# Attention heads on eight cores: in each slot TensorE multiplies the turned blocks of the slot before with the values, and only then turns two new blocks

## The chip, the cores and the metric

The kernel runs on the 8 cores of one Trainium2 chip, each core with one of the 8 graphs of the batch. A time is the device time, in microseconds (us), of the slowest core. Engines are called as the profile calls them: PE is TensorE (PEld its weight loads), DVE VectorE, ACT ScalarE, POOL GpSimd, SP SyncE.

## What is computed

Four graph layers follow one another, each added to its input and normalised. The change lies in the second one, which runs eight attention heads over 1024 nodes and then an output layer of the same form:

```python
def gat_layer(x, graph, W, b):
    h = x @ W
    s = jnp.einsum('bnd,bmd->bnm', h, h) * graph
    s = jnp.where(s == 0.0, NEG_INF, s)
    a = jax.nn.softmax(s, axis=2)
    return jnp.einsum('bnm,bmd->bnd', a, h) + b
heads = jax.vmap(lambda W, b: gat_layer(flow_x, graph, W, b))(Wh, bh)
```

Here x is 1024 x 64 on each core, there are 8 heads of width 128, and the graph is a 1024 x 1024 mask.

## The kernel before

`heads()` works through the eight heads in **slots**. A slot handles one tile of 128 rows of the scores of one head: slot s belongs to head u = s // 8 and row tile i = s % 8, 64 slots in all and ten more in which the last work runs out. Every engine has its own loop over the slots, written out in program order; semaphores tie the loops together, and each engine takes its instructions in that order.

For one slot the work passes through the engines like this:

- **Scores, S(s).** PE, L884: four matmuls into one of two score buffers `S_ps`.
- **Mask and row maximum.** DVE, L1082: one operation over 128 x 1024.
- **Exponentials.** ACT, L991: 128 x 1024 into the buffer `P` of the chunk. Four slots make a chunk c of 512 rows; a chunk has eight blocks j of 128 columns, and a block is 128 columns of all four row tiles.
- **Turning, T(s).** PE, L896: two blocks, n = 2s-10 and 2s-9, of four transposes each, into one of three banks `T_ps`. Before a block the loop waits (`t_free`) until what used its bank three places earlier has been read. This and the next two steps are five slots behind the scores.
- **High half.** ACT, L982: `PTh` is the turned block, rounded. **Low half.** DVE, L1087: `PTl` is the turned block minus `PTh`; it counts `pt_lo` up.
- **Values, AV(s).** PE, L907: for the two blocks turned one slot ago, 2s-12 and 2s-11, one matmul with `PTh` and one with `PTl` each, added up over the eight blocks of a chunk in the one bank `O_ps`. Each block waits for its `pt_lo`. The first block of a chunk also waits for `att_done`, since it begins to overwrite `O_ps`.
- **Take.** DVE, L1056, once in four slots (s % 4 == 1, from s = 9): `att` is `O_ps` of a finished chunk times the reciprocal row sums. It stands in DVE's order between the low halves of the slot's two blocks; for the last two chunks it is L1053.

Once in four slots each, PE has two further matmuls at the end of a slot: z (L917, s % 4 == 0) and h2 (L950, s % 4 == 3), which use the `T_ps` banks too. They, the take's helpers on ACT (L977) and POOL (L1028 to L1037) and DVE's addition L1075 turn `att` into the input of the output layer.

Once per head, in the slot with i = 5, the projection **y** of the next head is made: PE multiplies it behind S(s) (L857), ACT copies it (L962), and DVE completes it (L1045) at the very end of its slot. S of i = 7 uses the same score buffer and waits for L1045.

PE's order within a slot is S, then y where there is one, then T, then AV, then z or h2. DVE's order is L1075 where there is one, mask, low half of the first block, take where there is one, low half of the second block, reciprocals (L1098), L1045 where there is one. ACT's order is L977, the two high halves, the copy of y, the exponentials, L1006. SP brings the reciprocal rows to memory and back, some four slots ahead of the take that uses them.

Of the kernel before, what the change touches and what calls it, by code (L numbers as in the profile page):

```python
# [34 lines left out]
def wait(eng, sem, value):  # L35

    if value > 0:
        eng.wait_ge(sem, value)
# [47 lines left out]
def tile(t):  # L86
    return slice(128 * t, 128 * t + 128)
# [675 lines left out]
def heads(nc, k):  # L763
# [6 lines left out]
    BLOCKS = CHUNKS * 8  # L770
    with ExitStack() as ctx:
# [6 lines left out]
        P = [sb(f"P{i}", [128, 4, N]) for i in range(2)]  # L778
# [37 lines left out]
        def t_item(c, j):  # L816
            return 10 * c + 1 + j + (j > 5)
# [7 lines left out]
        def t_bank(item):  # L825
            return T_ps[item % 3]

        def t_free(pe, item):

            for last in range(item - 3, 0, -3):  # L830
                c, place = divmod(last - 1, 10)
                if place == H2_PLACE and c >= 2:
                    return wait(pe, acc_done, c - 1)
                if place == Z_PLACE and c >= 1:
                    return wait(pe, z_done, c)
                if place not in (H2_PLACE, Z_PLACE) and c < CHUNKS:
                    return wait(pe, pt_lo, 8 * c + place + 1 - (place > H2_PLACE))

        @block.sync
        def _(sp):  # L840


            for c in range(CHUNKS - 2):
                wait(sp, rb_in, 16 * (c - 1))
                wait(sp, att_done, c - 1)
                sp.wait_ge(r_ready, c + 1)
                sp.dma_start(k.row_dram[c % 2].rearrange("(p q) -> p q", q=4), rden[c % 2][:, :]).then_inc(k.row_stored, 16)
                sp.wait_ge(k.row_stored, 16 * (c + 1))
                sp.dma_start(rB[c % 2][:, :], k.row_dram[c % 2:c % 2 + 1, :].broadcast_to([128, 512])).then_inc(rb_in, 16)

        @block.tensor
        def _(pe):
            def project(u, r):
                wait(pe, s_taken, r - 1)
                for part in range(2):
                    for ch in HALVES:
                        last = pe.matmul(S_ps[r % 2][:, ch], k.g_stack[:, u, :], x_cols[:, part, ch], start=(part == 0),  # L857
                                         stop=(part == 1))
                last.then_inc(s_filled, 1)

            keep_busy(pe, S_ps[1][:, 0:512], k.ones, 2)
            for n in range(2):
                pe.wait_ge((doubled, doubled_late)[n], 1)
                for i in range(4):
                    last = pe.transpose(xT[n][:, tile(i)], x2[:, 4 * n + i, :, :].rearrange("p a c -> p (a c)"), k.ident[:, :])
                last.then_inc(x_turned, 1)

            keep_busy(pe, S_ps[1][:, 0:512], k.ones, 3)
            for n, ch in enumerate(HALVES):
                pe.wait_ge(x_lo, n + 1)  # L870
                for part in range(2):
                    last = pe.matmul(S_ps[0][:, ch], k.g_stack[:, 0, :], x_cols[:, part, ch], start=(part == 0), stop=(part == 1))
                last.then_inc(y_filled, 1)
            for s in range(SLOTS + 10):
                if s < SLOTS:
                    u, i = s // NT, s % NT
                    r = item(u, i)
                    if s == 0:
                        keep_busy(pe, S_ps[1][:, 0:512], k.ones, 3)
                        pe.wait_ge(y_first, 1)  # L880
                    wait(pe, s_taken, r - 1)
                    for part in range(2):
                        for ch in HALVES:
                            last = pe.matmul(S_ps[r % 2][:, ch], y_st[u % 2][:, tile(i)], x_cols[:, part, ch],  # L884
                                             start=(part == 0), stop=(part == 1))
                    last.then_inc(s_filled, 1)
                    if i == 5 and u < HEADS - 1:
                        project(u + 1, y_item(u))
                for n in (2 * s - 10, 2 * s - 9):
                    if 0 <= n < BLOCKS:  # L890
                        c, j = n // 8, n % 8
                        if j == 0:
                            pe.wait_ge(exp_done, 4 * c + 4)
                        t_free(pe, t_item(c, j))
                        for q in range(4):
                            last = pe.transpose(t_bank(t_item(c, j))[:, tile(q)], P[c % 2][:, q, tile(j)], k.ident[:, :])  # L896
                        last.then_inc(turned, 1)
                for v in (2 * s - 12, 2 * s - 11):
                    if 0 <= v < BLOCKS:
                        c, j = v // 8, v % 8  # L900
                        if v == 0:
                            pe.wait_ge(rows_lo, 1)
                        if j == 0:
                            wait(pe, att_done, c)
                        pe.wait_ge(pt_lo, v + 1)
                        for part in (PTh, PTl):
                            last = pe.matmul(O_ps[:, :], x_rows[:, j, :, :].rearrange("p a c -> p (a c)"), part[v % 4][:, :],  # L907
                                             start=(j == 0 and part is PTh), stop=(j == 7 and part is PTl))
                        last.then_inc(av_done, 1)
                c = CHUNKS - 1 if s == SLOTS + 6 else (s - 12) // 4  # L910
                if s % 4 == 0 and 0 <= c < CHUNKS - 2:

                    pe.wait_ge(w_split, 4)
                    pe.wait_ge(parts_done, c + 1)
                    t_free(pe, z_item(c))
                    for part in (w_hi, w_lo):
                        last = pe.matmul(t_bank(z_item(c))[:, :], part[:, c // 2, :], att_parts[:, :], start=(part is w_hi),  # L917
                                         stop=(part is w_lo))
                    last.then_inc(z_filled, 1)
                if s == SLOTS + 2:  # L920

                    pe.wait_ge(s_taken, item(HEADS - 1, NT - 1) + 1)
                    pe.wait_ge(acc_done, CHUNKS - 3)
                    pe.matmul(h_ps[:, HALVES[0]], k.two[:, :], k.acc[:, HALVES[0]], start=True, stop=False)
                if s == SLOTS + 6:

                    pe.wait_ge(z_done, CHUNKS - 1)
                    pe.matmul(h_ps[:, HALVES[0]], k.w_out[:, HEADS - 1, :], k.last[0][:, :], start=False, stop=True).then_inc(h_first, 1)
                if s in (SLOTS + 4, SLOTS + 6):

                    pe.wait_ge(att_done, c + 1)
                    t_free(pe, z_item(c))
                    pe.matmul(t_bank(z_item(c))[:, :], k.w_twice[:, c // 2, :], att[:, :], start=True, stop=True).then_inc(z_filled, 1)
                if s in (SLOTS, SLOTS + 2):

                    n = (s - SLOTS) // 2
                    c = CHUNKS - 2 + n
                    pe.wait_ge(r_ready, c + 1)
                    pe.wait_ge(s_taken, item(HEADS - 1, NT - 2) + 1)
                    for q in range(4):  # L940
                        last = pe.transpose(last_row[n][:, tile(q)], rden[c % 2][:, q:q + 1].broadcast_to([128, 128]), k.ident[:, :])
                    last.then_inc(row_f, 1)
                c = (s - 15) // 4
                if s % 4 == 3 and 0 <= c < CHUNKS - 2:

                    pe.wait_ge(w_split, 2)
                    pe.wait_ge(cat_done, c + 1)
                    t_free(pe, h2_item(c))
                    for part in (cat_hi, cat_lo):
                        last = pe.matmul(t_bank(h2_item(c))[:, :], w_out[:, c // 2, :, :].rearrange("p a f -> p (a f)"),  # L950
                                         part[c % 2][:, :], start=(part is cat_hi), stop=(part is cat_lo))
                    last.then_inc(h2_done, 1)
            pe.wait_ge(acc_done, CHUNKS - 2)
            pe.matmul(h_ps[:, HALVES[1]], k.two[:, :], k.acc[:, HALVES[1]], start=True, stop=False)
            pe.wait_ge(z_done, CHUNKS)
            pe.matmul(h_ps[:, HALVES[1]], k.w_out[:, HEADS - 1, :], k.last[1][:, :], start=False, stop=True)
# [838 lines left out]
```

## Time and profile before

| | before |
|---|---|
| median of 3 runs | 467.3 us (466.63 to 468.2) |
| profiled execution, device time | 466.42 us |
| its span, slowest core (core 1) | 464.7 us; the other cores 462.4 to 464.2 us |
| PE busy in the span | 413.2 us, 89% |
| DVE busy | 362.9 us, 78% |
| ACT busy | 325.8 us, 70% |
| POOL busy | 213.6 us, 46% |
| mean granted TensorE clock, core 1 | 0.956 |
| first and last mask operation of the heads (L1082) | start at 137.1 and 328.1 us |

The span runs from the first to the last instruction of a core; the device time of the same execution is 1.7 us longer. Matmuls are pipelined: a recorded matmul of 0.40 us may begin 0.23 us behind the one before it, so the time that PE needs is read from start to start, and not from the durations. A weight load and the matmul that uses it stand as two records. In brackets behind a row stands how long the engine had been idle and what released it.

### The profile page before, as it was taken

What the parts mean: (1) busy time and instruction counts of PE and PEld (TensorE: products, weight loads), DVE (VectorE), ACT (ScalarE), POOL (GpSimd) and SP (SyncE); (2) the same over time, 40 slices, a digit from 0 to 9 for tenths busy, and PEclk for the clock granted to TensorE, in tenths of its full rate; (3) what the DMA queues carried; (4) which work ended last, traced back from release to release, by engine and by line L of the source; (5) the groups of instructions that cost most, each with busy time, mean ns of one, the idle gap of its engine ahead of it and who ended that gap; (6) DMA issues with size and microseconds to landing.
All of it is one profiled execution on the core that took longest, in us unless ns stands there. A gap on an engine that the chain in (4) does not pass through costs nothing. (4 is left out here: it accounts for less than half of the span.)

```text
span 464.7 us, 6457 instructions; the slowest of 8 cores (462.4 to 464.7 us)
## 1 busy us (share of the span) xinstructions
PE 413.2 (89%) x2229; PEld 317.6 (68%) x2229; DVE 362.9 (78%) x586; ACT 325.8 (70%) x507; POOL 213.6 (46%) x179
## 2 busy tenths in 40 slices
PE   6969889989979999999999999999998977893993
PEld 5536577768856878878787878888756755631772
DVE  7868789998768989899998989899756877636312
ACT  4597888999448878787887878888846841872221
POOL 3679898996124234444344444344407004462001
PEclk9979999999779999999999999999999995997898
DMA  4996400000000122221120122212000000000001
GB/s 102 258 215 122 87 1 1 0 1 0 2 0 0 25 24 23 25 23 25 23 24 11 14 23 24 23 24 24 2 0 1 1 0 2 0 1 1 0 0 24
DMA packets 13955, 13.43 MB, mean 29 GB/s; under 512 B 8482, under 2 KB 9698, under 8 KB 13922
## 3 DMA queue, kind: packets, MB, share of 16 engines
q1 hardware_dynamic: 11618, 6.72, 10.4%
q0 software_dynamic: 2304, 6.29, 6.0%
q8 instruction: 18, 0.29, 0.3%
q14 instruction: 15, 0.12, 0.1%
HBM read 14.82 MB, written 0.29 MB: 33 GB/s over the span
## 5 line engine op out<-in xcount | busy, mean ns | idle before, releaser
L1087 DVE TENSOR_TENSOR heads_PTl<-heads_T_ps,heads_PTh 128x512 fp32r<-128x512 f32 x128 | 83.4, 684 | 10.1 <-ACT heads_PTh L982 10.1
L1082 DVE CUSTOM_DVE_ANT_0 heads_neg<-layer_S_ps,program_mask 128x1024 f32<-128x1024 f32 x64 | 77.6, 1216 | 9.9 <-PE layer_S_ps L884 9.1
L982 ACT ACTIVATE heads_PTh<-heads_T_ps 128x512 fp32r<-128x512 f32 x128 | 69.2, 589 | 22.0 <-PE heads_T_ps L896 21.7
L991 ACT ACTIVATE heads_P<-heads_neg,heads_nmax 128x1024 f32<-128x1024 f32 x64 | 74.0, 1157 | 12.9 <-DVE heads_nmax L1082 10.5
L270 POOL TENSOR_TENSOR first_y<-first_y,first_e 128x1024 f32<-128x1024 f32 x31 | 73.4, 2392 | 3.8 <-ACT first_e L546 3.3
L884 PE MATMUL layer_S_ps<-heads_x_cols,heads_y_st 128*128 128x512 f32 x256 | 70.7, 399 | 3.2 <-DVE heads_y_st L1045 2.5
L896 PE MATMUL heads_T_ps<-program_ident,heads_P 128*128 128x128 f32 x512 | 68.4, 274 | 1.9 <-DVE heads_PTl L1087 1.9
L896 PEld LDWEIGHTS heads_T_ps<-program_ident,heads_P 128*128 128x128 f32 x512 | 59.4, 141 | 12.9 <-DVE heads_PTl L1087 4.9
L884 PEld LDWEIGHTS layer_S_ps<-heads_x_cols,heads_y_st 128*128 128x128 f32 x256 | 47.1, 188 | 18.5 <-DVE heads_y_st L1045 5.6
L907 PE MATMUL heads_O_ps<-heads_PTh,heads_x_rows 128*128 128x512 f32 x128 | 56.6, 442 | 0.0
L907 PE MATMUL heads_O_ps<-heads_PTl,heads_x_rows 128*128 128x512 f32 x128 | 50.6, 395 | 0.0
L680 DVE SCALAR_TENSOR_TENSOR first_y<-first_hT,first_agg,first_beta_ps 128x1024 f32<-128x1024 f32 x32 | 40.7, 1276 | 8.4 <-PE first_beta_ps L320 5.3
L542 ACT ACTIVATE first_y<-first_y,first_agg 128x1024 f32<-128x1024 f32 x32 | 36.8, 1149 | 9.3 <-DVE first_y L680 8.6
L1028 POOL TENSOR_TENSOR heads_att_sum<-heads_att,heads_att_below 64x512 f32<-64x512 f32 x14 | 17.9, 1280 | 45.2 <-issue 19.3
L1035 POOL CAST heads_cat_hi<-heads_cat 128x512 fp32r<-128x512 f32 x14 | 8.6, 611 | 64.7 <-ACT heads_cat L1006 64.7
L546 ACT ACTIVATE first_e<-first_y 128x1024 f32<-128x1024 f32 x32 | 34.0, 1061 | 1.0
L715 DVE TENSOR_TENSOR first_y<-first_y,first_coef_ps 128x1024 f32<-128x1024 f32 x28 | 33.9, 1212 | 0.8 <-PE first_coef_ps L320 0.8
L326 PE MATMUL first_g_ps<-program_ident,first_y 128*128 128x128 f32 x256 | 32.1, 273 | 0.0
L326 PEld LDWEIGHTS first_g_ps<-program_ident,first_y 128*128 128x128 f32 x256 | 29.4, 141 | 3.5 <-ACT first_ti L566 0.4
L907 PEld LDWEIGHTS heads_O_ps<-heads_PTh,heads_x_rows 128*128 128x128 f32 x128 | 24.2, 189 | 3.6 <-DVE heads_PTl L1087 0.5
L907 PEld LDWEIGHTS heads_O_ps<-heads_PTl,heads_x_rows 128*128 128x128 f32 x128 | 24.3, 190 | 3.1 <-issue 0.2
L320 PE MATMUL first_coef_ps<-first_coef,first_sel 128*128 128x512 f32 x56 | 19.8, 435 | 6.6 <-DVE first_y L715 5.3
(388 smaller groups left out, 779.7 us busy)
## 6 DMA issues: line engine op xcount, KB each, us to landing
program_adjT<-in_adjT_dram POOLq DMA_DIRECT2D x8, 512.0 KB, 10.3
heads_rB<-row_dram SPq DMA_DIRECT2D x14, 256.0 KB, 6.1
program_mask<-in_adj_dram POOLq DMA_DIRECT2D x8, 256.0 KB, 19.3
program_wT<-in_WhT_dram SPq DMA_DIRECT2D x2, 256.0 KB
program_w_twice<-in_L_gnn_Wh_dram SPq DMA_DIRECT2D x2, 256.0 KB
program_x<-in_x_dram SPq DMA_DIRECT2D x1, 256.0 KB, 3.6
first_y<-in_HT_dram SPq DMA_DIRECT2D x1, 256.0 KB, 5.7
first_y<-in_xT_dram SPq DMA_DIRECT2D x1, 256.0 KB, 6.7
```

The lines of the kernel that those rows point to most:

```text
L270: pool.tensor_tensor(ys, ys, e[s % 4][:, :], ALU.add).then_inc(S["t_pool"], 1)
L326: last = pe.matmul(g_ps[:, tile(t)], y[j % RING][:, tile(t)], k.ident[:, :], is_transpose=True, start=(j == 0 and t == 4 * n), stop=(j == ...
L542: act.activation(ys, ys, ACT.Relu, bias=agg[:, 1, s:s + 1], scale=-1.0).then_inc(S["w_done"], 1)
L546: act.activation(es, ys, ACT.Exp, scale=-1.0).then_inc(S["e_done"], 1)
L680: dve.scalar_tensor_tensor(out=y[s % RING][:, :], in0=hT[:, :], scalar=agg[:, 0, s:s + 1], in1=beta_ps[s % 2][:, :], op0=ALU.subtract, op1 ...
L884: last = pe.matmul(S_ps[r % 2][:, ch], y_st[u % 2][:, tile(i)], x_cols[:, part, ch], start=(part == 0), stop=(part == 1))
L896: last = pe.transpose(t_bank(t_item(c, j))[:, tile(q)], P[c % 2][:, q, tile(j)], k.ident[:, :])
L907: last = pe.matmul(O_ps[:, :], x_rows[:, j, :, :].rearrange("p a c -> p (a c)"), part[v % 4][:, :], start=(j == 0 and part is PTh), stop=( ...
L982: act.activation(PTh[n % 4][:, :], t_bank(t_item(n // 8, n % 8))[:, :], ACT.Copy).then_inc(pt_hi, 1)
L991: act.activation(P[c % 2][:, i % 4, :], neg[i % 2][:, :], ACT.Exp, bias=nmax[:, i % 2, :], scale=-1.0, accum_out=den[c % 2][:, i % 4:i % 4 ...
L1082: dve.tensor_tensor_reduce(neg[i % 2][:, :], S_ps[r % 2][:, :], k.mask[:, i, :], -1.0, 3.0e38, ALU.add, ALU.min, nmax[:, i % 2, :]).then_i ...
L1087: dve.tensor_tensor(PTl[n % 4][:, :], t_bank(t_item(n // 8, n % 8))[:, :], PTh[n % 4][:, :].bitcast(F32), ALU.subtract).then_inc(pt_lo, 1)
```

## The change

In PE's loop over the slots the block of code that multiplies with the values moves ahead of the block that turns. Within a slot the order was S, y, T, AV, z or h2, and is S, y, AV, T, z or h2. No instruction is added or removed, no wait is added or removed, the numbers of the blocks are the same, and the order on ACT, DVE, POOL and SP is the same. After the change L907 is L898 and L896 is L908.

```diff
@@ -886,15 +886,6 @@
                     last.then_inc(s_filled, 1)
                     if i == 5 and u < HEADS - 1:
                         project(u + 1, y_item(u))
-                for n in (2 * s - 10, 2 * s - 9):
-                    if 0 <= n < BLOCKS:
-                        c, j = n // 8, n % 8
-                        if j == 0:
-                            pe.wait_ge(exp_done, 4 * c + 4)
-                        t_free(pe, t_item(c, j))
-                        for q in range(4):
-                            last = pe.transpose(t_bank(t_item(c, j))[:, tile(q)], P[c % 2][:, q, tile(j)], k.ident[:, :])
-                        last.then_inc(turned, 1)
                 for v in (2 * s - 12, 2 * s - 11):
                     if 0 <= v < BLOCKS:
                         c, j = v // 8, v % 8
@@ -907,6 +898,15 @@
                             last = pe.matmul(O_ps[:, :], x_rows[:, j, :, :].rearrange("p a c -> p (a c)"), part[v % 4][:, :],
                                              start=(j == 0 and part is PTh), stop=(j == 7 and part is PTl))
                         last.then_inc(av_done, 1)
+                for n in (2 * s - 10, 2 * s - 9):
+                    if 0 <= n < BLOCKS:
+                        c, j = n // 8, n % 8
+                        if j == 0:
+                            pe.wait_ge(exp_done, 4 * c + 4)
+                        t_free(pe, t_item(c, j))
+                        for q in range(4):
+                            last = pe.transpose(t_bank(t_item(c, j))[:, tile(q)], P[c % 2][:, q, tile(j)], k.ident[:, :])
+                        last.then_inc(turned, 1)
```

PE's queue in one slot with s % 4 == 2, the slot behind a take, before the change:

```order
L884 MATMUL layer1_S_ps1<-heads_x_cols,heads_y_st1 128x512 [waits heads_s_taken]
L884 MATMUL layer1_S_ps1<-heads_x_cols,heads_y_st1 128x512 x3
L896 MATMUL heads_T_ps0<-program_ident,heads_P0 128x128 [waits heads_z_done]
L896 MATMUL heads_T_ps0<-program_ident,heads_P0 128x128 x3
L896 MATMUL heads_T_ps1<-program_ident,heads_P0 128x128 [waits heads_pt_lo]
L896 MATMUL heads_T_ps1<-program_ident,heads_P0 128x128 x3
L907 MATMUL heads_O_ps<-heads_PTh0,heads_x_rows 128x512 [waits heads_pt_lo,heads_att_done]
L907 MATMUL heads_O_ps<-heads_PTl0,heads_x_rows 128x512
L907 MATMUL heads_O_ps<-heads_PTh1,heads_x_rows 128x512 [waits heads_pt_lo]
```

The values come last here, behind both turned blocks. And the same slot after it:

```order
L884 MATMUL layer1_S_ps1<-heads_x_cols,heads_y_st1 128x512 [waits heads_s_taken]
L884 MATMUL layer1_S_ps1<-heads_x_cols,heads_y_st1 128x512 x3
L898 MATMUL heads_O_ps<-heads_PTh0,heads_x_rows 128x512 [waits heads_pt_lo,heads_att_done]
L898 MATMUL heads_O_ps<-heads_PTl0,heads_x_rows 128x512
L898 MATMUL heads_O_ps<-heads_PTh1,heads_x_rows 128x512 [waits heads_pt_lo]
L898 MATMUL heads_O_ps<-heads_PTl1,heads_x_rows 128x512
L908 MATMUL heads_T_ps0<-program_ident,heads_P0 128x128 [waits heads_z_done]
L908 MATMUL heads_T_ps0<-program_ident,heads_P0 128x128 x3
```

The eight transposes stood between the scores and the values, and the values now follow the scores directly; their waits for `pt_lo` and `att_done` moved with them, and the transposes stand behind those waits.

DVE's queue in the slot ahead of it, with the take between two low halves; these rows are the same before and after the change:

```order
L1087 TENSOR_TENSOR heads_PTl0<-heads_T_ps1,heads_PTh0 128x512 [waits heads_pt_hi]
L1056 TENSOR_TENSOR heads_att<-heads_O_ps,heads_rB0 128x512 [waits heads_rb_in,heads_z_filled,heads_av_done]
L1087 TENSOR_TENSOR heads_PTl1<-heads_T_ps2,heads_PTh1 128x512 [waits heads_pt_hi]
L1098 RECIPROCAL heads_rden1<-heads_den1 128x4 [waits row_stored,heads_exp_done]
L1082 ISA heads_neg0,heads_nmax<-layer1_S_ps1,program_mask 128x1024 [waits heads_s_filled,heads_exp_done]
L1082 ISA heads_nmax 128x1
```

The low half of the second block (PTl1) is what the second `pt_lo` wait in PE's rows above asks for. Nothing moved on this engine; what moved is the place in PE's order from which it is waited for.

## Rows read from the trace of the kernel before

**Rows 1.** Windows view, core 1: one whole head, then two other stretches of the program.

```profile
core 1: us, PE busy (x) PEld busy (x) DVE busy (x) ACT busy (x) POOL busy (x), PEclk, DMA share, GB/s
219.76:245.56 25.80, 25.16 (x142) 20.83 (x141) 23.76 (x40) 21.16 (x37) 11.45 (x10) 1.00 0.17 21
48.00:60.00 12.00, 10.06 (x52) 6.42 (x51) 8.90 (x9) 10.20 (x12) 10.66 (x5) 1.00 0.29 57
380.00:400.00 20.00, 14.17 (x84) 11.58 (x84) 16.37 (x36) 6.46 (x8) 5.35 (x9) 0.74 0.01 1
```

**Rows 2.** Waits view of that head: us in total, times, longest.

```profile
PEld layer_S_ps L884 <- DVE heads_y_st L1045: 0.8, 1, 0.8
...
PEld heads_T_ps L896 <- DVE heads_PTl L1087: 0.5, 1, 0.5
```

**Rows 3.** Timeline of PE in that head: start, duration, line, operation, count [idle before <-releaser].

```profile
217.90 1.09 PE L884 MATMUL layer_S_ps<-heads_x_cols,heads_y_st 128*128 128x512 f32 x4
...
219.76 1.03 PE L896 MATMUL heads_T_ps<-program_ident,heads_P 128*128 128x128 f32 x8
220.55 0.48 PE L907 MATMUL heads_O_ps<-heads_PTh,heads_x_rows 128*128 128x512 f32 x1
...
221.57 1.08 PE L884 MATMUL layer_S_ps<-heads_x_cols,heads_y_st 128*128 128x512 f32 x4
222.49 1.03 PE L896 MATMUL heads_T_ps<-program_ident,heads_P 128*128 128x128 f32 x8
...
224.86 1.19 PE L884 MATMUL layer_S_ps<-heads_x_cols,heads_y_st 128*128 128x512 f32 x4 [0.40 <-DVE heads_y_st L1045]
225.88 0.60 PE L896 MATMUL heads_T_ps<-program_ident,heads_P 128*128 128x128 f32 x4
226.72 0.66 PE L896 MATMUL heads_T_ps<-program_ident,heads_P 128*128 128x128 f32 x4 [0.24 <-DVE heads_PTl L1087]
...
228.16 0.40 PE L950 MATMUL heads_T_ps<-heads_cat_hi,heads_w_out 128*128 128x512 f32 x1
...
228.62 1.09 PE L884 MATMUL layer_S_ps<-heads_x_cols,heads_y_st 128*128 128x512 f32 x4
...
245.56 1.03 PE L896 MATMUL heads_T_ps<-program_ident,heads_P 128*128 128x128 f32 x8
```

**Rows 4.** Timeline of ACT, high halves of the same blocks.

```profile
220.39 1.09 ACT L982 ACTIVATE heads_PTh<-heads_T_ps 128x512 fp32r<-128x512 f32 x2 [1.33 <-PE heads_T_ps L896]
```

**Rows 5.** Timeline of DVE in the same slots.

```profile
221.02 0.69 DVE L1087 TENSOR_TENSOR heads_PTl<-heads_T_ps,heads_PTh 128x512 fp32r<-128x512 f32 x1 [0.65 <-ACT heads_PTh L982]
221.77 1.09 DVE L1056 TENSOR_TENSOR heads_att<-heads_O_ps,heads_rB 128x512 f32<-128x512 f32 x1
222.77 0.69 DVE L1087 TENSOR_TENSOR heads_PTl<-heads_T_ps,heads_PTh 128x512 fp32r<-128x512 f32 x1
...
223.57 1.23 DVE L1045 TENSOR_TENSOR heads_y_st<-layer_S_ps,heads_y_st 64x1024 fp32r<-64x1024 f32 x1
224.83 1.22 DVE L1082 CUSTOM_DVE_ANT_0 heads_neg<-layer_S_ps,program_mask 128x1024 f32<-128x1024 f32 x1
...
225.98 1.28 DVE L1087 TENSOR_TENSOR heads_PTl<-heads_T_ps,heads_PTh 128x512 fp32r<-128x512 f32 x2
```

**Rows 6.** Timeline of PE from the last scores on (slots 63, 66 and 69).

```profile
326.58 1.08 PE L884 MATMUL layer_S_ps<-heads_x_cols,heads_y_st 128*128 128x512 f32 x4
...
336.75 0.50 PE L907 MATMUL heads_O_ps<-heads_PTh,heads_x_rows 128*128 128x512 f32 x1
337.09 0.40 PE L907 MATMUL heads_O_ps<-heads_PTl,heads_x_rows 128*128 128x512 f32 x1
...
343.43 0.80 PE L907 MATMUL heads_O_ps<-heads_PTh,heads_x_rows 128*128 128x512 f32 x1
```

**Rows 7.** Timeline of DVE in slot 65.

```profile
335.42 0.68 DVE L1053 TENSOR_TENSOR heads_att<-heads_O_ps,heads_last_rB 128x512 f32<-128x512 f32 x1
336.02 0.68 DVE L1087 TENSOR_TENSOR heads_PTl<-heads_T_ps,heads_PTh 128x512 fp32r<-128x512 f32 x1
```

## The prediction

> **What bounds the kernel now.** I first read which engine sets the length of the heads stage, in the windows view. One whole head takes 25.80 us [rows 1]; PE is busy for 25.16 us of it, DVE for 23.76 us and ACT for 21.16 us. Since a record of PE covers pipelined time, I also added PE's work from start to start [rows 3]. An ordinary slot is S 0.92 us (221.57 to 222.49), T 0.79 (219.76 to 220.55) and AV 1.02 (220.55 to 221.57): 2.73 us. The projection y adds 0.94 us (217.90 to 219.76 is 1.86, less S), and each of the four pairs z and h2 adds 0.46 (228.16 to 228.62). A head is 8 x 2.73 + 0.94 + 4 x 0.46 = 24.62 us. PE bounds the stage, and it stands still for 1.18 us per head.
>
> The waits view says where [rows 2], and the timeline when [rows 3]. S of the slot with i = 7 comes 3.29 us behind the S before it (221.57 to 224.86) instead of 2.73, because it waits for L1045; then its first matmuls take 1.02 us instead of 0.92. The second turned block of that slot starts 0.84 us behind the first (225.88 to 226.72) instead of 0.40: its bank is held until a low half is done. All other slots run without a gap, so PE's waits for DVE are met early there. What keeps them early is the order: between T of one slot and AV of the next, which needs it, PE has an AV, an S and another T to do.
>
> **What the change does to that.** No work comes or goes. POOL, SP, ACT and DVE keep their order; the DMAs of the reciprocal rows and POOL's four steps behind a take have several slots of time, which only get longer, and I cost them at nothing. What moves is the distance on PE from T(s) to AV(s+1). It was AV + S + T of the next slot; it becomes S alone. PE, if nothing stops it, now goes from the start of T(s) to the second block of AV(s+1) in one slot less the last two matmuls: 2.73 - 0.46 = 2.27 us.
>
> The chain that has to fit into this goes over three engines. From the start of T to the high half: 0.63 us (219.76 to 220.39, [rows 3, 4], ACT was idle). From the high half to the low half: 0.63 (220.39 to 221.02, [rows 4, 5], DVE was idle). From the first low half to the second: 0.60 (a pair takes 1.28, one alone 0.68 [rows 5, 7]). From the start of a low half to the PE instruction that waited for it: 0.74 (225.98 to 226.72, [rows 3, 5]). The kernel before has one place where AV itself stands in this wait, in the run-out: the low half at 336.02 lets the matmul at 336.75 go, 0.73 us [rows 6, 7]. Sum: **2.60 us, against 2.27**.
>
> In a slot with a take the second low half stands behind it on DVE, 1.00 us later (221.77 to 222.77 [rows 5]): **3.60 us against 2.27**. A restarted PE also shows its first weight load: that is the 0.10 us of S above, and the AV matmuls at 336.75 and 337.09 are 0.34 us apart where 0.23 is usual [rows 6]. I take 0.10 per stall. Bounds: 0, and 0.20, twice the row.
>
> Behind the waiting AV on PE stands T of the same slot, which feeds the next high half. So the stall is not absorbed: chain, the last two matmuls and T form a loop. Its length is chain + 0.46 + 0.10, against what PE needs.
>
> - **Take half of a head** (four slots without y). Behind the take: 3.60 + 0.56 = 4.16 against 2.73, +1.43. The next slot: 2.60 + 0.56 = 3.16 against 2.73, +0.43. In the other two slots z or h2 gives PE 3.19 us to do, and the loop of 3.16 fits. Together +1.86, for the takes of s = 9, 17, ... 57 and of s = 61 (the last head projects no y): 8 x 1.86 = 14.9 us. The first block of a chunk also waits for the take itself; it is 1.09 us long [rows 5], so that wait ends with the second block's, and costs nothing of its own.
> - **y half** (the slots with i = 5 to 8). Here DVE sets the pace before the change, from the low half at 221.02 through the take, L1045 and the mask to the low half at 225.98, which lets PE go on [rows 5]. T of the first slot now starts one AV later, and the low half with it: +0.93. The take's wait for AV goes (221.77 instead of 221.62): -0.15. What holds PE at the end is no longer a bank that the first low half frees, but AV's second block, which needs the second low half: +0.60. From there to the next S PE has 1.90 us to do, as before (226.72 to 228.62 [rows 3]; now 0.46 + 0.10 + 0.79 + 0.09, which AV loses to its start behind T, + 0.46). The wait of S for L1045 is hidden in this. Together +1.38, six times; the first head has neither AV nor take in that slot and pays 0.60. 8.9 us. The stalls of today are thus not a gain to be subtracted: the same chain of DVE runs on, later.
> - **Run-out.** From S(63) to the first AV of slot 69 it was 16.85 us (326.58 to 343.43 [rows 6]). Now T(63) starts 0.92 + 0.93 behind S(63), five loops of 3.16 lead to T(68), slot 65 adds 0.60 for its L1053 between the low halves (335.42 to 336.02 [rows 7]), and from T(68) to AV(69) it is 0.63 + 0.63 + 0.74: 20.25 us, +3.4. AV(69) leads to the last take, and all that follows waits for that, so it counts in full.
>
> Sum: 14.9 + 8.9 + 3.4 = +27.2 us. The profiled execution took 466.4 us, so **493.6 us**. The median shown is 0.9 us above that execution.
>
> **A rule that speaks against the change still more.** Across the head the granted clock is 1.00, that is 2.4 GHz [rows 1]. PE's share of work in a head falls to about 24.6 / 29.0 = 85%, and the row from 48 to 60 us shows 84% busy at 1.00 [rows 1], so the sum keeps that clock. The Trainium skill, TensorE: Matmul & The Clock Gate, section "A second HAM failure mode: psum-queue depth-cycling", says that a PE which idles briefly and often between groups of matmuls makes its clock swing between the two levels. By that rule the result would be the clock rival below; the rows here bear it out only at a lower share of work.
>
> **Rivals.**
> - *The waits are met anyway* (faster). One place decides: the second low half would have to let PE go within 2.27 us of T, behind a take too. Then PE keeps only its 24.6 us per head, the 1.18 us go in seven heads, and it is 466.4 - 8.3 = 458.1 us. For it: DVE idles 2.0 us per head. Against it: DVE takes its instructions in order, and the take lies in front of that low half; 1.3 us are missing.
> - *The handoffs are shorter than the rows show.* If the chain lost 0.33 us, ordinary slots would fit. Then a take half costs 1.00 + 0.10, eight times 8.8; the y halves keep 8.9, since they hang on the order alone; the run-out loses 5 x 0.43 and costs 1.2. +18.9, 485.3 us. For it: the handoffs were measured on idle engines. Against: the rows agree to 0.01 us.
> - *The clock falls.* From 380 to 400 us PE was busy for 71% of the time at a mean clock of 0.74 [rows 1]. In the heads that would be 24.6 / 0.74 = 33.3 us per head instead of 25.8, +60 us in eight heads: about 526 us.
> - *It does nothing.* Were the stage's length DVE's, PE's stalls would be absorbed: 467 us. Against: DVE's idle 2.0 us per head cannot take up 3.2.
>
> **How the numbers follow.** Forecast 0.79, handoffs 0.10, clock 0.04, faster 0.04, nothing 0.03. The forecast's own range is 487 to 499: below, without the restarts (16 in the take halves, 6 in the y halves and 5 in the run-out, 27 x 0.10 = 2.7 us) and with half of the run-out hidden, some 489, and 2 us for the handoffs; above, restarts twice as dear, 496.3, and the 0.9 us to the median and as much of spread. With the handoffs' case the range is 483 to 499. A measurement of this kernel can tell some 0.3% from no change. Faster 0.04, same 0.03, slower 0.93.
>
> **What would show it.** Right: the clock stays at 1.00 in the heads; a whole head takes some 29.0 us (25.80 + 1.86 + 1.38); AV appears as waiting for DVE's low halves, a little over 1 us behind every take and 0.3 to 0.4 us one slot later; the waits of rows 2 shrink to nearly nothing; no other engine is busier; other stages last as long as before. Wrong: a head under 27 us, or AV without waits, would mean that the chain is shorter than I add up; a head over 31 us, that something else waits behind AV.

## Result and profile after

The changed kernel takes **494.99 us** (median of 4 runs), the kernel before 466.97 us beside it (4 runs): ratio 1.0603, 95% interval 1.0586 to 1.062. Runs in which the cores of a die had a lower clock (522.05 us here, 482.68 us of one kernel below) stand in the medians and are left out of the ratios. The profiled execution took 495.08 us, span 493.4 us on its slowest core, core 7; against the profiled execution before that is +28.7 us. The forecast was 493.6 us, +27.2.

All of it lies in the heads and their run-out. The first S starts at 135.91 us before and 136.27 after, and from the first values matmul of slot 69 to the end of the span it is 121.3 us before and 121.0 after; what grew lies between the two.

Windows view after, core 7: one whole head from the turned block of one y slot to the next, then most of the stage. The columns are those of [rows 1].

```profile
231.12:260.16 29.04, 26.24 (x142) 20.11 (x141) 24.17 (x39) 21.27 (x37) 11.41 (x10) 1.00 0.16 19
150.00:342.00 192.00, 173.37 (x921) 131.46 (x921) 158.53 (x259) 139.89 (x244) 72.22 (x63) 1.00 0.13 19
```

A head takes 29.04 us instead of 25.80, and the forecast for it was 25.80 + 1.86 + 1.38 = 29.04. PE's granted clock is 1.00 in both stretches. DVE and ACT are as busy as before, to half a microsecond.

Waits view of that head after:

```profile
PEld heads_O_ps L898 <- DVE heads_PTl L1087: 3.3, 9, 1.1
...
PEld heads_O_ps L898 <- DVE heads_att L1056: 2.9, 2, 1.5
```

The two waits of [rows 2] are gone from this head: S no longer waits for L1045, a turned block no longer for a bank. In their place the values (L898) wait, nine times for a low half and twice for the take. These rows are waits of the weight load, which stands ahead of its matmul; while it waits, PE can still be at work, so their sum of 6.2 us is more than PE stood still. The wait that was removed cost 1.18 us per head, the waits that replaced it 4.4: 29.04 less the 24.62 us of PE's work.

Timeline of PE after: S of the y slot, its turned blocks, the values and turned blocks of the next two slots, the first S of the next head, then the same around a take without y and S of the next y slot.

```profile
228.35 1.09 PE L884 MATMUL layer_S_ps<-heads_x_cols,heads_y_st 128*128 128x512 f32 x4
...
231.12 1.03 PE L908 MATMUL heads_T_ps<-program_ident,heads_P 128*128 128x128 f32 x8
...
234.11 0.50 PE L898 MATMUL heads_O_ps<-heads_PTh,heads_x_rows 128*128 128x512 f32 x1 [1.02 <-DVE heads_att L1056]
234.44 0.40 PE L898 MATMUL heads_O_ps<-heads_PTl,heads_x_rows 128*128 128x512 f32 x1
234.71 0.50 PE L898 MATMUL heads_O_ps<-heads_PTh,heads_x_rows 128*128 128x512 f32 x1
...
235.28 1.03 PE L908 MATMUL heads_T_ps<-program_ident,heads_P 128*128 128x128 f32 x8
...
237.92 0.51 PE L898 MATMUL heads_O_ps<-heads_PTh,heads_x_rows 128*128 128x512 f32 x1 [0.67 <-DVE heads_PTl L1087]
...
238.52 0.50 PE L898 MATMUL heads_O_ps<-heads_PTh,heads_x_rows 128*128 128x512 f32 x1
...
239.09 1.03 PE L908 MATMUL heads_T_ps<-program_ident,heads_P 128*128 128x128 f32 x8
...
240.42 1.09 PE L884 MATMUL layer_S_ps<-heads_x_cols,heads_y_st 128*128 128x512 f32 x4
...
245.48 1.03 PE L908 MATMUL heads_T_ps<-program_ident,heads_P 128*128 128x128 f32 x8
...
248.49 0.51 PE L898 MATMUL heads_O_ps<-heads_PTh,heads_x_rows 128*128 128x512 f32 x1 [1.05 <-DVE heads_att L1056]
...
249.09 0.50 PE L898 MATMUL heads_O_ps<-heads_PTh,heads_x_rows 128*128 128x512 f32 x1
...
249.67 1.04 PE L908 MATMUL heads_T_ps<-program_ident,heads_P 128*128 128x128 f32 x8
...
252.84 1.04 PE L908 MATMUL heads_T_ps<-program_ident,heads_P 128*128 128x128 f32 x8
...
257.38 1.09 PE L884 MATMUL layer_S_ps<-heads_x_cols,heads_y_st 128*128 128x512 f32 x4
```

Timeline of DVE after, in the same y slot and the one behind, and in the slot behind the take without y:

```profile
232.39 0.69 DVE L1087 TENSOR_TENSOR heads_PTl<-heads_T_ps,heads_PTh 128x512 fp32r<-128x512 f32 x1 [1.57 <-ACT heads_PTh L982]
233.00 1.05 DVE L1056 TENSOR_TENSOR heads_att<-heads_O_ps,heads_rB 128x512 f32<-128x512 f32 x1
233.97 0.68 DVE L1087 TENSOR_TENSOR heads_PTl<-heads_T_ps,heads_PTh 128x512 fp32r<-128x512 f32 x1
...
237.18 1.28 DVE L1087 TENSOR_TENSOR heads_PTl<-heads_T_ps,heads_PTh 128x512 fp32r<-128x512 f32 x2
...
250.93 1.29 DVE L1087 TENSOR_TENSOR heads_PTl<-heads_T_ps,heads_PTh 128x512 fp32r<-128x512 f32 x2 [0.69 <-ACT heads_PTh L982]
```

Read the ring in these rows. T of the y slot starts at 231.12; the first low half follows at 232.39, 1.27 us later (0.63 + 0.63 in the prediction), the take at 233.00, the second low half at 233.97; the second values matmul pair starts at 234.71, 0.74 us behind it; the next T at 235.28. The first pair waits for the take itself, until 234.11. It needs 0.60 us and is done just when the second low half lets the second pair go, so the take's own wait costs nothing, as the prediction had it. The margin is small: from 234.44 on the usual 0.23 us end at 234.67, 0.04 us ahead of 234.71. The prediction had not worked out that margin, and in this point it was lucky. Behind a take without y, T to T is 245.48 to 249.67, **4.19 us** (4.16 was forecast), and the next one 249.67 to 252.84, **3.17 us** (3.16). The clock rival does not show: PE idled for up to 1.05 us several times a head, and the granted clock of the stage stayed at 1.00 (2.4 GHz). The Trainium skill (TensorE: Matmul & The Clock Gate, "A second HAM failure mode: psum-queue depth-cycling") tells of a kernel in which a PE that idles briefly and often between groups of matmuls makes its clock swing; this trace does not agree with that.

Two places cost more than forecast. Timeline of PE after, turned blocks of slots 7 to 9:

```profile
152.08 1.03 PE L908 MATMUL heads_T_ps<-program_ident,heads_P 128*128 128x128 f32 x8
...
155.25 1.04 PE L908 MATMUL heads_T_ps<-program_ident,heads_P 128*128 128x128 f32 x8
...
158.44 1.03 PE L908 MATMUL heads_T_ps<-program_ident,heads_P 128*128 128x128 f32 x8
```

And the run-out, S and T of slot 63 and the first values matmul of slot 69:

```profile
351.29 1.17 PE L884 MATMUL layer_S_ps<-heads_x_cols,heads_y_st 128*128 128x512 f32 x4
...
353.68 1.03 PE L908 MATMUL heads_T_ps<-program_ident,heads_P 128*128 128x128 f32 x8
...
372.39 0.50 PE L898 MATMUL heads_O_ps<-heads_PTh,heads_x_rows 128*128 128x512 f32 x1
```

The first rows are 3.17 and 3.19 us apart. The prediction let slots with z or h2 fit, but z begins in slot 12 and h2 in slot 15, so the ring also sets slots 8 and 9 and the one from 11 to 12. From S(6) to S(13) the changed kernel needs 24.45 us where the one before needed 20.80, +3.65, and the forecast for these slots was 0.60 + 1.86 = 2.46. In the run-out S(63) to values(69) is 21.10 us against 16.85 [rows 6], and S(61) to S(63) 6.82 against 5.48: together +5.59, forecast 1.86 + 3.4 = 5.26. Taken by itself S(63) to values(69) is 0.85 us over the forecast's 20.25. Some 0.5 of that is the ring's last step into T(63), which comes 2.39 us behind S(63) and not 1.85, and which S(61) to S(63) is short of; 0.2 is the step from T(66) to T(67), 3.39 us (363.81 to 367.20), in which PE also has L924 and L941 to do.

### The profile page after: what moved, and what is told of

Same layout as the page of the kernel before. It is cut to its first block and busy times, and to the rows that moved or that the text cites. A ratio compares the mean times of both kernels' runs of the same rounds, so it can differ in the third digit from the quotient of the medians.

```text
span 493.4 us, 6457 instructions; the slowest of 8 cores (491.4 to 493.4 us)
## 1 busy us (share of the span) xinstructions
PE 423.3 (86%) x2229; PEld 311.3 (63%) x2229; DVE 365.8 (74%) x586; ACT 326.3 (66%) x507; POOL 213.2 (43%) x179
## 5 line engine op out<-in xcount | busy, mean ns | idle before, releaser
L898 PE MATMUL heads_O_ps<-heads_PTh,heads_x_rows 128*128 128x512 f32 x128 | 58.6, 458 | 22.6 <-DVE heads_att L1056 14.5
L884 PE MATMUL layer_S_ps<-heads_x_cols,heads_y_st 128*128 128x512 f32 x256 | 72.6, 406 | 1.0 <-DVE heads_nmax L1082 0.7
L908 PE MATMUL heads_T_ps<-program_ident,heads_P 128*128 128x128 f32 x512 | 66.2, 272 | 0.0
L908 PEld LDWEIGHTS heads_T_ps<-program_ident,heads_P 128*128 128x128 f32 x512 | 59.8, 141 | 8.7
L898 PEld LDWEIGHTS heads_O_ps<-heads_PTh,heads_x_rows 128*128 128x128 f32 x128 | 23.9, 187 | 54.7 <-DVE heads_PTl L1087 30.5
L884 PEld LDWEIGHTS layer_S_ps<-heads_x_cols,heads_y_st 128*128 128x128 f32 x256 | 45.2, 188 | 10.9 <-DVE heads_nmax L1082 2.3
L898 PE MATMUL heads_O_ps<-heads_PTl,heads_x_rows 128*128 128x512 f32 x128 | 50.6, 395 | 0.0
L898 PEld LDWEIGHTS heads_O_ps<-heads_PTl,heads_x_rows 128*128 128x128 f32 x128 | 24.2, 189 | 1.3
```

## Experiments

Every kernel was compared with the kernel before on its own chip (466.3 to 466.5 us there). For the halves of a head, S to S is read from the timelines of the profiled runs: the y half from S of i = 5 to S of the next head's i = 0 (fourth head), the take half from there to S of i = 5. The heads around them agree to 0.05 us.

| kernel | median us | ratio to before, 95% | y half | take half |
|---|---|---|---|---|
| before | 466.3 to 467.0 | 1 | 10.72 | 15.08 |
| the change | 494.99 | 1.0603 (1.0586 to 1.062) | 12.07 | 16.96 |
| old order in the run-out | 492.04 | 1.0549 (1.0533 to 1.0566) | 12.07 | 16.95 |
| take first | 482.90 | 1.0352 (1.0333 to 1.037) | 11.11 | 16.21 |
| take last | 499.69 | 1.0714 (1.0697 to 1.0731) | 12.08 | 17.39 |
| y behind the values (old order) | 462.43 | 0.9915 (0.9899 to 0.993) | 9.98 | 15.07 |
| values first only behind a take | 472.54 | 1.0131 (1.0114 to 1.0148) | 10.72 | 15.77 |
| values first only in a take's slot | 476.38 | 1.0218 (1.0202 to 1.0233) | 11.56 | 15.69 |
| values first only in the other two | 477.13 | 1.023 (1.0213 to 1.0247) | 11.33 | 15.71 |
| the same, L977 behind the high halves | 477.23 | 1.0241 (1.0208 to 1.0274) | 11.35 | 15.71 |
| values first only in slots with z | 467.81 | 1.0025 (1.0015 to 1.0034) | 10.73 | 15.16 |

**Old order in the run-out.** In all variants of PE's order, its two pieces of code became two functions, and one line chooses:

```diff
+                for step in (values, turn) if s < SLOTS else (turn, values):
+                    step(s)
```

> The changed order in slots 0 to 63, the old order (turn, then values) in the ten run-out slots. Loop theory (turned block, high half, low half, second values matmul, next turned block close a ring on each slot): the run-out term of the prediction, 3.4 us, goes, the rest stays: 495.0 - 3.4 = 491.6 us. Rival (in the run-out the transposed reciprocal rows and their copies set the pace, and the order does not matter): 495.0 us. First values matmul of slot 69 some 17 to 18 us behind S(63) by the first, about 21 us by the second.

492.04 us, 2.95 less than the changed kernel. S(63) to values(69) is 17.84 us, 3.26 less. The run-out term is real and of the size forecast; the rival is out.

**Take first.** DVE's take ahead of both low halves:

```diff
+                if s % 4 == 1 and s < SLOTS + 5:
+                    take((s - 9) // 4)
                 for n in (2 * s - 10, 2 * s - 9):
                     if 0 <= n < BLOCKS:
                         dve.wait_ge(pt_hi, n + 1)
...
-                        if s % 4 == 1 and n == 2 * s - 10:
-                            take((s - 9) // 4)
```

> The changed kernel with DVE's take ahead of both low halves of its slot instead of between them. Loop theory: in a slot with a take DVE idles 0.66 to 1.57 us before the first low half, and the take fits into that time since its values are done before the turning now. Take halves: the second low half comes 0.75 us earlier, 8 x 0.75 = 6.0; y halves: 0.97 earlier with all of DVE's chain behind it, 6 x 0.97 = 5.8. 495.0 - 11.8 = 483.2 us, a head 29.0 - 1.7 = 27.3 us. Rival (the high halves on ACT, or att_done itself, hold PE; where the take stands among the low halves does not matter): 495 us.

482.90 us. The y half lost 0.96 us and the take half 0.75, as worked out ahead. Timeline of DVE (take, both low halves) in one take's slot:

```profile
241.98 1.09 DVE L1056 TENSOR_TENSOR heads_att<-heads_O_ps,heads_rB 128x512 f32<-128x512 f32 x1
242.98 1.29 DVE L1089 TENSOR_TENSOR heads_PTl<-heads_T_ps,heads_PTh 128x512 fp32r<-128x512 f32 x2
```

PE, the turned blocks of that slot and the values of the next, which wait for the low halves:

```profile
241.44 1.03 PE L908 MATMUL heads_T_ps<-program_ident,heads_P 128*128 128x128 f32 x8
...
243.82 0.47 PE L898 MATMUL heads_O_ps<-heads_PTh,heads_x_rows 128*128 128x512 f32 x1 [0.41 <-DVE heads_PTl L1089]
...
244.36 0.46 PE L898 MATMUL heads_O_ps<-heads_PTh,heads_x_rows 128*128 128x512 f32 x1
```

The take now stands ahead of the pair, which follows in one piece, and the values go on 0.84 us behind the start of the pair. The take still costs something in this slot: the first low half begins at 242.98, 1.54 us behind T (241.44) instead of 1.27, so of the take's 1.00 us 0.27 are left. In a y slot the 1.57 us that DVE idles in the changed kernel take in all of it. The order of three instructions on another engine is worth 12 us here, between the changed kernel and this one. What it does with PE's old order was not tried.

**Take last.** The same two lines behind the loop over the low halves instead.

> The changed kernel with DVE's take behind both low halves. It separates the two waits that end together in the slot behind a take: the second low half, and the take itself (the first block of a chunk waits for att_done). If both hold PE as read from the trace (take begun to PE released 1.1 us, then the first block's two matmuls 0.6): the take ends 0.6 us later and the second low half no longer decides, take halves +0.56 each, y halves unchanged because DVE's mask covers it: 495.0 + 8 x 0.56 = 499.5 us. Rival (only the second low half holds PE, as the prediction counted it): 1.0 us less in each take half, 495.0 - 8.0 = 487.0 us.

499.69 us; the take half costs 0.43 more, not less. Timelines of DVE and PE there:

```profile
248.05 1.29 DVE L1087 TENSOR_TENSOR heads_PTl<-heads_T_ps,heads_PTh 128x512 fp32r<-128x512 f32 x2 [0.65 <-ACT heads_PTh L982]
249.25 1.04 DVE L1056 TENSOR_TENSOR heads_att<-heads_O_ps,heads_rB 128x512 f32<-128x512 f32 x1
```

PE of the same kernel, the first pair of values matmuls behind that take:

```profile
250.35 0.50 PE L898 MATMUL heads_O_ps<-heads_PTh,heads_x_rows 128*128 128x512 f32 x1 [1.60 <-DVE heads_att L1056]
...
250.92 0.40 PE L898 MATMUL heads_O_ps<-heads_PTh,heads_x_rows 128*128 128x512 f32 x1
...
251.39 1.03 PE L908 MATMUL heads_T_ps<-program_ident,heads_P 128*128 128x128 f32 x8
```

The low halves were done in time, and PE waits for the take all the same, 1.10 us from its start: `att_done` holds the first block of the chunk. So the take stands in the ring twice, ahead of the second low half and ahead of the first values, and both waits count. The 0.56 came out as 0.43 because the second pair follows the first without a stop of its own: 250.35 to 250.92 is 0.57 against 0.60 in the changed kernel, and from there to the next T it is 0.47 (250.92 to 251.39) against 0.58 (249.09 to 249.67). The take halves make 3.4 of the 4.7 us; the rest lies in the run-out, which was not costed: from S(63) to the end of the span it is 143.5 us against 142.1.

**y behind the values, in the order before.** PE's projection moves to the end of its slot, and ACT takes the exponentials first:

```diff
-                    if i == 5 and u < HEADS - 1:
-                        project(u + 1, y_item(u))
...
+                if s < SLOTS and i == 5 and u < HEADS - 1:
+                    project(u + 1, y_item(u))
```

```diff
-                    if i == 5 and u < HEADS - 1:
-                        take_hi(u + 1, y_item(u))
                     c = s // 4
...
                                    accum_out=den[c % 2][:, i % 4:i % 4 + 1]).then_inc(exp_done, 1)
+                    if i == 5 and u < HEADS - 1:
+                        take_hi(u + 1, y_item(u))
```

> The kernel before, order of turning and values untouched; the projection y stands behind the values of its slot instead of ahead of the turning, and ACT takes the exponentials of that slot before its copy of y. Theory (PE's 1.18 us of stalls per head come from DVE's chain in the y slot, which starts late because the turned blocks wait behind y): the first low half of that slot starts 0.7 us earlier, L1045 ends before S asks for it, and the bank wait of the second turned block shrinks by 0.1 to 0.2: 0.7 us less in each of seven heads, 467.0 - 4.9 = 462.1 us, a head 25.1 us. Rival (DVE's sum of work in the y half sets the pace wherever y stands, or the later copy on ACT takes the place of the wait): 467 us or more.

462.43 us, 0.85% faster than the kernel before (interval 0.70 to 1.01%). The two moves, on PE and on ACT, were not tried one by one. Timelines of DVE and of PE, from S of the y slot on:

```profile
219.79 0.69 DVE L1087 TENSOR_TENSOR heads_PTl<-heads_T_ps,heads_PTh 128x512 fp32r<-128x512 f32 x1
...
222.33 1.23 DVE L1045 TENSOR_TENSOR heads_y_st<-layer_S_ps,heads_y_st 64x1024 fp32r<-64x1024 f32 x1 [0.18 <-ACT heads_y_st L962]
```

PE of the same kernel:

```profile
217.40 1.10 PE L884 MATMUL layer_S_ps<-heads_x_cols,heads_y_st 128*128 128x512 f32 x4
...
223.79 1.07 PE L884 MATMUL layer_S_ps<-heads_x_cols,heads_y_st 128*128 128x512 f32 x4
224.70 0.60 PE L894 MATMUL heads_T_ps<-program_ident,heads_P 128*128 128x128 f32 x4
225.48 0.66 PE L894 MATMUL heads_T_ps<-program_ident,heads_P 128*128 128x128 f32 x4 [0.18 <-DVE heads_PTl L1087]
```

The first low half comes 2.39 us behind S of its slot instead of 3.12 (217.90 to 221.02 in [rows 3, 5]), L1045 ends at 223.56, and S at 223.79 does not wait. The second turned block still starts 0.78 us behind the first (0.84 before). So the wait of S came from y's place ahead of the turned blocks, and not from the order of turning and values. ACT's copy was not what held L1045 before, since L1045 starts without idle time in [rows 5]. The wait for the bank stays, and its cause was not tried.

**Values first in some slots only.** Three kernels share out the four slots of a chunk. The condition is `s < SLOTS and` one of `s % 4 == 2`, `s % 4 == 1`, `s % 4 in (0, 3)`.

> The kernel before, with the values ahead of the turning only in the slots behind a take (s % 4 == 2, up to slot 63). Loop theory: only one side of the ring is shortened. From the turned block of the take's slot to the second block of the values PE now has 0.79 + 1.02 + 0.92 + 0.46 = 3.19 us to do against a chain of 3.60, so +0.41 and 0.10 for the restart in each of eight take halves; the next slot does not stall (chain 2.60 against 3.05); the y halves stay, since DVE holds them anyway: 467.0 + 4.1 = 471.1 us. Rival (it is the place behind the scores alone that costs, 1.43 in each take half as in the changed kernel): 467.0 + 11.4 = 478.4 us.

> The kernel before, with the values ahead of the turning only in the slots with a take (s % 4 == 1, up to slot 63; every second one holds the projection y). Loop theory: the turned block comes one values group later, so to the next slot's second values block PE has 3.14 us to do against 3.60: +0.46 + 0.10 in eight take halves, 4.5 us; in the y halves all of DVE's chain starts 0.93 later less the 0.15 that the take no longer waits, +0.78 six times, 4.7 us: 467.0 + 9.2 = 476.2 us. Rival (a y half costs nothing as long as the slot behind keeps its old order): 471.5 us.

> The kernel before, with the values ahead of the turning only in the two slots of every four that neither hold a take nor follow one (s % 4 == 0 and 3, up to slot 63). Loop theory: no ring closes in the take halves, +0; in the y halves the last wait of PE is for the second low half instead of a bank that the first one frees, +0.60 in seven heads: 467.0 + 4.2 = 471.2 us. Rival (where no take is behind, the change is a gain: the bank wait of 0.44 us per head goes and nothing takes its place): 467.0 - 3.1 = 463.9 us.

The first cost 0 in the y half and 0.69 in the take half (expected 0 and 0.51), 472.54 us. In the trace the 0.18 more stands at the mask: T of a take's slot starts at 235.28 and the first low half at 236.74, right behind the mask and 1.46 us behind T instead of 1.26. The second cost 0.84 and 0.61 (0.78 and 0.56), 476.38 us. The third met its 0.60 in the y half (0.61), but cost 0.63 in the take half too, where nothing was expected: 477.13 us instead of 471.2. The rivals of the three, 478.4, 471.5 and 463.9 us, are out as well. The timeline of PE in that kernel, in the slot behind a take and the next one (L883 is turning, L871 the values):

```profile
244.54 1.03 PE L883 MATMUL heads_T_ps<-program_ident,heads_P 128*128 128x128 f32 x8
...
247.68 0.51 PE L871 MATMUL heads_O_ps<-heads_PTh,heads_x_rows 128*128 128x512 f32 x1
```

ACT there, with the copy that is L977 in the kernel before (L983 here), and the high halves (L988):

```profile
245.26 0.63 ACT L983 ACTIVATE heads_att_below<-heads_att 64x512 f32<-64x512 f32 x1 [0.18 <-DVE heads_att L1062]
245.79 1.06 ACT L988 ACTIVATE heads_PTh<-heads_T_ps 128x512 fp32r<-128x512 f32 x2
```

DVE there, the mask (L1088) and the low halves (L1093):

```profile
245.81 1.21 DVE L1088 CUSTOM_DVE_ANT_0 heads_neg<-layer_S_ps,program_mask 128x1024 f32<-128x1024 f32 x1
...
246.93 1.30 DVE L1093 TENSOR_TENSOR heads_PTl<-heads_T_ps,heads_PTh 128x512 fp32r<-128x512 f32 x2
```

From T to the first low half it takes 2.39 us, not 1.26: high and low halves start late although T is on time. ACT had L977 in front of the high halves, waiting for the take, and DVE the rest of the take's slot and the mask. In a take half of the changed kernel this does not show, since T of that slot is itself late by then: from 249.67 to the low half at 250.93 it is 1.26 us. Which of the two engines decides was tried next:

```diff
-                c = (s - 10) // 4
-                if s % 4 == 2 and 0 <= c < CHUNKS - 2:
-                    act.wait_ge(att_done, c + 1)
...
                         act.activation(PTh[n % 4][:, :], t_bank(t_item(n // 8, n % 8))[:, :], ACT.Copy).then_inc(pt_hi, 1)
+                c = (s - 10) // 4
+                if s % 4 == 2 and 0 <= c < CHUNKS - 2:
+                    act.wait_ge(att_done, c + 1)
...
```

> The kernel that has the values first in the slots with s % 4 == 0 and 3, which took 0.63 us more in each take half than expected, with ACT's copy of the lower half of att (L977, which waits for the take) behind the two high halves of its slot instead of ahead of them. In that kernel's trace the high half starts 1.25 us behind its turned block there, and the low half 1.14 us behind the high half. Theory A (DVE: take, second low half, reciprocals and mask stand ahead of the low half, 2.83 us from the start of the take on, so the values one slot later are released by DVE's queue whatever ACT does): the high half starts 0.63 us behind its turned block, and nothing else moves: 477.1 us. Theory B (ACT's copy in front of the high halves makes them late): 477.1 - 8 x 0.6 = 472.3 us.

Timeline of PE in this kernel, the same two places:

```profile
240.81 1.03 PE L883 MATMUL heads_T_ps<-program_ident,heads_P 128*128 128x128 f32 x8
...
243.94 0.50 PE L871 MATMUL heads_O_ps<-heads_PTh,heads_x_rows 128*128 128x512 f32 x1
```

ACT there, where the high half is now L983:

```profile
241.44 1.09 ACT L983 ACTIVATE heads_PTh<-heads_T_ps 128x512 fp32r<-128x512 f32 x2
```

DVE there, the mask and the low halves:

```profile
242.05 1.22 DVE L1088 CUSTOM_DVE_ANT_0 heads_neg<-layer_S_ps,program_mask 128x1024 f32<-128x1024 f32 x1
...
243.17 1.31 DVE L1093 TENSOR_TENSOR heads_PTl<-heads_T_ps,heads_PTh 128x512 fp32r<-128x512 f32 x2
```

With L977 moved, the high half starts 0.63 us behind T, the low half still 2.36 us behind it, right at the end of the mask, and the time is 477.23 us. It is DVE's queue; theory B is out.

**Values first in one slot of a chunk.** The condition is `s < SLOTS and s % 4 == 0`, the slots with z at their end.

> The kernel before, with the values ahead of the turning only in the slots with s % 4 == 0, those with z at their end. Both theories on the 0.63 us place it in the slots with s % 4 == 3 (behind the slot behind a take), and the 0.60 of the y half too. Then this order costs nothing where the turned blocks are one full slot old: within 0.3% of the kernel before, 466.4 us. Rival (values ahead of turning cost wherever they stand, at least a transition on PE or a later high half): 466.4 + 16 x 0.3 = 471 us.

467.81 us, ratio 1.0025: 1.3 us more, small, with an interval of 0.15 to 0.34% above the kernel before. The y half and the take half change by 0.01 and 0.08; S(6) to S(13) in the first head, where no z stands in slot 8, by 0.42 (21.22 against 20.80). The rival's 471 us is out. Where the pairs h2 and z stand between turned blocks and values, as in the later heads, the order is all but free.

## Why the prediction held

- **What bounds the stage, and that nothing is gained.** PE with 24.62 us of work per head, held up by DVE's chain in the y half. Shown by the y kernel: move y, and the stalls shrink by 0.74 us per head, with turning and values as they were.
- **The distance from T to the values.** Shown by the three part kernels: each slot's own order matters by what is left between T and values, and the slots with z cost next to nothing. The one case that does not follow from the distance alone is named under the chain's parts.
- **Take half, +1.86.** Measured 1.88. Both terms are seen in the rows, 4.19 and 3.17 us from T to T. Take first and take last show that it is DVE's order around the take that makes the first of them.
- **y half, +1.38.** Measured 1.35. Its parts were also seen alone: 0.84 for T one values group later (0.78 by the prediction's own parts, 0.93 - 0.15), 0.61 for the second low half in place of the bank (0.60).
- **First head, +0.60 and one take half.** This was mis-sized: 3.65 us instead of 2.46. The term took the slots of every chunk alike, with z and h2 to cover two of four, while z begins in slot 12 and h2 in slot 15.
- **Run-out, +3.4.** Small miss: 0.3 us more, with the slots 61 to 63. The experiment puts 3.0 to 3.3 us on the order there.
- **The sum.** 27.2 forecast, 28.7 measured between the profiled executions; the first head (1.2) and the run-out (0.3) make up the difference of 1.5.
- **The chain's parts.** 0.63, 0.63, 0.60, 1.00 and 0.74 were taken from the kernel before, two of them on idle engines, and held to 0.04 us in the changed kernel. One expectation built on them failed, in the kernel with the values first in the two other slots: there DVE was not idle when T arrived, and the chain was 1.1 us longer than these parts add up to; in the kernel with the values first behind a take it was 0.2 longer for the same reason. In the take halves the prediction did not meet this, since T comes later in the changed kernel; in the y halves it had costed DVE's queue.
- **Rivals.** Faster: out, a take's 1.3 us were missing and stayed missing. Shorter handoffs: out, T to T is 3.17. Clock: out, it stayed at 1.00. For this the prediction set PE's worked time, 85%, beside a row of recorded time, 84%, which counts overlapping matmuls longer; recorded alike, a head after stands at 26.24 of 29.04 us, 90%. Nothing: out.

The extra cost of a stop, 0.10 us, was seen in the rows (234.11 to 234.44 between matmuls that are 0.23 apart elsewhere) but not varied by itself.

## What to carry to other kernels

In a pipeline over several engines, the order of two independent pieces on the busiest engine sets how long a result may take to come back. Add the chain over the other engines, from start to release, and compare it with what the busy engine does in between; if it is longer, each turn of the ring pays the difference, and the waiting piece should stand as late as it can. A wait that ends on a given engine is best cured where that engine's chain starts: here the projection stood in front of the turned blocks, and moving it behind the values, with ACT's copy of it, gave 0.85%. A chain measured on idle engines is a lower bound; look at what stands ahead in each queue when the work arrives.

## What was not expected of the hardware

Nothing in the times of single instructions. The clock held where a fall was thought possible: in the changed kernel PE is stopped for 4.4 of the 29.04 us of a head, 15%, in pieces of up to 1.05 us, and with the take last in pieces of up to 1.64 us; between 150 and 342 us the granted clock is 1.00 in both.
